# First two heads of a pair turn all four probability tiles on TensorE; weight loads queued behind turned tiles; an output product and two splits moved

## The chip, the cores and the metric

One core of one Trainium2 chip (trn2) runs the program. The metric is the device time of one execution in microseconds. The kernel before takes 1582.4 us, the median of three runs (1581.63 to 1583.71).

## The reference

Four batches of 512 rows by 512 columns pass through two layers. Layer 0 is a cross attention with one head, then a linear layer whose weights are rounded to -1, 0 or 1 times a scale. Layer 1 is a cross attention with 16 query heads over 8 groups of keys and values, then a gated MLP of which two of four neighbouring values are kept. The change lies in the attention of layer 1 alone:

```python
q = (text_hidden @ Wq).reshape(B, T_text, N_HEADS, HEAD_DIM).transpose(0, 2, 1, 3)
k = (vision_tokens @ Wk).reshape(B, T_vis, N_KV_HEADS, HEAD_DIM).transpose(0, 2, 1, 3)
v = (vision_tokens @ Wv).reshape(B, T_vis, N_KV_HEADS, HEAD_DIM).transpose(0, 2, 1, 3)
scores = jnp.einsum('bhtd,bhsd->bhts', q, k) / scale
scores = jnp.where(mask, scores, -jnp.inf)
attn = jax.nn.softmax(scores, axis=-1)
out = jnp.einsum('bhts,bhsd->bhtd', attn, v)
out = out.transpose(0, 2, 1, 3).reshape(B, T_text, N_HEADS * HEAD_DIM)
return out @ Wo
```

## The kernel before

**Tiles.** Two batches form a pair; the two pairs run one after the other. All products are made with fp32r halves: an operand is split into a rounded high half (a copy on ScalarE) and the rest as a low half (a subtraction on VectorE or GpSimd), and a product is three matmuls (`products`, `three`). A tile has 128 partitions and 512 columns, four tiles make the 512 rows of a batch.

**Order.** The order of all steps is written out by hand in lists (`first_layers_order`, `group_order`, `last_group_order`, `mlp_order`). Each engine walks through the same list (`run`) and does, in that order, what the step asks of it. Steps in brackets: T (transpose one tile of probabilities on TensorE, `turn4`, four transposes against the identity, L744, then copy L967 and subtraction L1064), S (scores of one tile of the next head, then the VectorE pass with mask and minimum L1157 and the exp on ScalarE L949), RS (reciprocal on VectorE L1167 and normalisation on GpSimd L661), PV (probabilities by V, L868, accumulated over four tiles in one bank), Q, K, V (projections, L719), Y (output product of both heads with Wo, added to x on VectorE L1202), WK, WV, WQ, WO (splits of freshly loaded weights: copy L1030 on ScalarE, subtraction L672 on GpSimd).

**Heads.** A group of keys has two query heads and two batches, so four heads are done per group, 32 per pair. `head` lays out one of them: its own T and PV steps interleaved with the S and RS steps of the head that follows, with the slots g0 to g5 for other work. `group_order` fills these slots. Seven of the eight groups go through it, in twos (even and odd), and the middle ones in a loop; the eighth is `last_group_order`.

**Turned tiles.** Of the four probability tiles of a head two (j = 0, 1) are turned by T. The other two are turned in blocks of 32 by VectorE's STREAM_TRANSPOSE (TZ, L1182), one head ahead, then stored to DRAM and read back in another order (`turn_blocks`, two stores and two reads per head). ScalarE copies them (TD, L972), and VectorE and GpSimd make the low half of one tile each (TL, L1174 and L679). These are used by the third and fourth PV. In the last group all four tiles go through T.

**Engine order.** ScalarE puts off the exp of a score tile until the next step that isn't S or RS (`exps`). The SP queue issues, per two groups: tiles of heads 0 to 2, a wait for the split of WO, a load of Wo, a wait for WQ's, loads of Wq with Wk and of Wv, tiles of heads 3 to 6, the same for the next weights, tiles of head 7.

The step that orders a head (L122):

```python
return [t[0], s[0], t[1], s[1], *g0, v[0], n[0], s[2], *g1, v[1], n[1], ("TD", 0), s[3], ("TD", 1), n[2], *g2,
        n[3], ("TL", 0), ("TL", 1), *tz, *g3, v[2], *g4, v[3], *g5]
```

Of the kernel before, what the change touches and what calls it, by code (L numbers as in the profile page):

```python
# [30 lines left out]
NT = S // P  # L31
KD, KC = D // P, C // P
GROUPS, HPG, DH = 8, 2, 128
# [4 lines left out]
TURNED = 2  # L38
# [53 lines left out]
def first_layers_order(first):  # L92
# [8 lines left out]
    else:  # L101
# [9 lines left out]
        n[0][0][1], s[0][0][3], xt[1][2], n[0][0][2], n[0][0][3], xt[1][3], ("V", 1, 0), ("TZ", 0, 0), ("TZ", 0, 1),  # L111
# [3 lines left out]
def head(b, h, ahead, g0, g1, g2, g3, g4, g5, turn=True):  # L115


    *ahead, odd = ahead
    t, v = [("T", b, h, j) for j in range(NT - TURNED)], [("PV", b, h, j, odd) for j in range(NT)]
    s, n = [("S", *ahead, i) for i in range(NT)], [("RS", ahead[1], ahead[0], i) for i in range(NT)]  # L120
    tz = [("TZ", ahead[1], q) for q in range(TURNED)] if turn else []
    return [t[0], s[0], t[1], s[1], *g0, v[0], n[0], s[2], *g1, v[1], n[1], ("TD", 0), s[3], ("TD", 1), n[2], *g2,  # L122
            n[3], ("TL", 0), ("TL", 1), *tz, *g3, v[2], *g4, v[3], *g5]


def group_order(first, odd, turn=True):


    y = [[("Y", b, i) for i in range(NT)] for b in (0, 1)]
    yp = [[]] * NT if first else [[t] for t in y[1]]  # L130
    k1 = [] if first else [("K", 1)]
    v1 = [[], []] if odd else [[] if first else [("V", 1, 0)], [("V", 1, 1)]]
    v0, wv = ([[("V", 0, 0)], [("V", 0, 1)]], [("WV",)]) if odd else ([[], []], [])
    o = head(0, 0, (0, 1, odd), [], k1, v1[0], [("Q", 1, 0)], v1[1], [*yp[0], ("WK",), *wv])
    o += head(0, 1, (1, 0, odd), [], yp[1], yp[2], [("Q", 1, 1)], [("WQ", 0)], [*yp[3], ("WO", 0)])
    o += head(1, 0, (1, 1, odd), [("WO", 1)], [("WQ", 1), ("K", 0)], [y[0][0]], [("Q", 0, 0)], [], [y[0][1]])
    o += head(1, 1, (0, 0, odd), [], v0[0], [y[0][2]], [("Q", 0, 1)], v0[1], [y[0][3]], turn)
    return o
# [134 lines left out]
TURNS = (GROUPS - 1) * 2 * HPG  # L273


def build(nc, x_in, xt_in, ctxt_in, mask_in, wqk0_in, bqk0_in, w0t_in, b0_in,
# [5 lines left out]
    with ExitStack() as es:  # L282
# [180 lines left out]
        def stand(eng):  # L463


            eng.nop(nofuse=True)
# [4 lines left out]
        def _(sp):  # L471
# [38 lines left out]
            def turn_blocks(pair, k, n):  # L510

                turns, heads = n + pair * TURNS, n + pair * GROUPS * HPG * 2
# [6 lines left out]
                for q in range(TURNED):  # L519
# [3 lines left out]
                                 blocks[k][q].rearrange("a q n -> q a n")).then_inc(turn_landed[q], 16)  # L523

            for pair in range(PAIRS):
# [47 lines left out]
                with sp.Fori(0, GROUPS // 2 - 1) as two:  # L573
                    split = sp.snap(two * W_TWO + w_base)
                    n = sp.snap(two * 8)
                    for k in range(3):
                        turn_blocks(pair, k % 2, n + k)
                    sp.wait_ge(w_split, split + 8)
                    stand(sp)
                    load_wo(two, 1)  # L580
                    sp.wait_ge(w_split, split + 9)
                    stand(sp)
                    load_qk(two + 1, 0)
                    load_v(two + 1)
                    for k in range(3, 7):
                        turn_blocks(pair, k % 2, n + k)
                    sp.wait_ge(w_split, split + 14)
                    stand(sp)
                    load_wo(two + 1, 0)
                    sp.wait_ge(w_split, split + 15)  # L590
                    stand(sp)
                    load_qk(two + 1, 1)
                    turn_blocks(pair, 1, n + 7)
                for k in range(3):
                    turn_blocks(pair, k % 2, 3 * 8 + k)
                sp.wait_ge(w_split, w_base + 3 * W_TWO + 8)
                load_wo(GROUPS // 2 - 1, 1)
                turn_blocks(pair, 1, 3 * 8 + 3)
# [707 lines left out]
```

## Time and profile before

| | |
|---|---|
| median of three runs | 1582.4 us |
| the profiled execution's own time | 1584.03 us |
| its span, first to last instruction | 1582.2 us |
| PE busy | 1539.9 us, 97% |
| VectorE (DVE), ScalarE (ACT), GpSimd (POOL) busy | 1025.0, 769.4, 696.1 us |
| mean granted clock of TensorE | 0.997 |
| STREAM_TRANSPOSE L1182 | 112, 1.09 us each |
| stores and reads of turned tiles | 112 and 112 |

PE is the engine that is busy nearly always, so the time is read off PE's timeline: its work and the few places where it waits. A line of a timeline has the start in us, the length in us, engine, line of the kernel, operation, what it writes and reads, and how many instructions are merged; a bracket at the end is the idle time before it and what released it. The layer-1 attention of pair 0 runs from 92.8 us. In the timelines L744 is a T step, L868 a PV step, and L719 everything else that goes through `products`.

### The profile page before, as it was taken

What the parts mean: (1) busy time and instruction counts of PE and PEld (TensorE: products, weight loads), DVE (VectorE), ACT (ScalarE), POOL (GpSimd) and SP (SyncE); (2) the same over time, 40 slices, a digit from 0 to 9 for tenths busy, and PEclk for the clock granted to TensorE, in tenths of its full rate; (3) what the DMA queues carried; (4) which work ended last, traced back from release to release, by engine and by line L of the source; (5) the groups of instructions that cost most, each with busy time, mean ns of one, the idle gap of its engine ahead of it and who ended that gap; (6) DMA issues with size and microseconds to landing.
All of it is one profiled execution on the core that took longest, in us unless ns stands there. A gap on an engine that the chain in (4) does not pass through costs nothing.

```text
span 1582.2 us, 22807 instructions
## 1 busy us (share of the span) xinstructions
PE 1539.9 (97%) x7260; PEld 1257.2 (79%) x7260; DVE 1025.0 (65%) x2071; ACT 769.4 (49%) x1480; POOL 696.1 (44%) x624
## 2 busy tenths in 40 slices
PE   9989999999999999999999899999999999999998
PEld 7767887787878788888877678877878778888886
DVE  7867777777776463445567777776777675535534
ACT  6565565555555442232446655554555554332321
POOL 4534544444443263453444544443552451742632
PEclk9999999999999999999999999999999999999999
DMA  5013322332221120220230233322332210210201
GB/s 199 32 59 126 103 90 100 111 103 84 96 90 41 54 81 14 67 66 14 86 135 17 94 104 111 117 81 84 116 109 81 67 67 27 80 54 27 66 0 53
DMA packets 95343, 122.81 MB, mean 78 GB/s; under 512 B 5648, under 2 KB 63504, under 8 KB 95120
## 3 DMA queue, kind: packets, MB, share of 16 engines
q1 hardware_dynamic: 94960, 120.35, 23.1%
q8 instruction: 46, 0.75, 0.2%
q10 hardware_dynamic: 288, 1.31, 0.2%
q14 instruction: 49, 0.40, 0.1%
HBM read 88.08 MB, written 33.55 MB: 77 GB/s over the span
## 4 chain that ended last, share of the span: by engine, by line
PE 66%; POOL 12%; issue 8%; ACT 6%; DVE 6%; DMA 1%; POOLq 0%; DVEq 0%; ACTq 0%; SPq 0%
PE bank L719 44%; PE bank L905 10%; PE bank L868 7%; POOL area L672 4%; POOL prob L661 3%; POOL area L679 3%; PE bank L744 3%; ACT prob L949 2%; DVE prob L1157 1%; PE bank L738 1%; PE bank L827 1%; ACT xn L992 1%; ACT area L972 1%; DVE area L1064 1%; ACT area L967 1%
## 5 line engine op out<-in xcount | busy, mean ns | idle before, releaser
L719 PE MATMUL bank<-xt,area 128*128 128x512 f32 x2304 | 538.2, 390 | 1.8 <-DVE prob L1209 1.4
L719 PE MATMUL bank<-area 128*128 128x512 f32 (+1 forms) x2160 | 523.9, 380 | 3.7 <-DVE area L1064 1.4
L719 PEld LDWEIGHTS bank<-xt,area 128*128 128x128 f32 x2304 | 431.1, 188 | 92.3 <-DVE prob L1209 2.2
L719 PEld LDWEIGHTS bank<-area 128*128 128x128 f32 x2160 | 374.5, 190 | 71.8 <-DVE area L1064 2.3
L661 POOL TENSOR_SCALAR prob<-prob,srec,any_valid 128x512 f32<-128x512 f32 x256 | 213.2, 835 | 398.6 <-DVE srec L1167 395.5
L672 POOL TENSOR_TENSOR area<-raw,area 128x512 fp32r<-128x512 f32 (+2 forms) x136 | 222.3, 1643 | 155.7 <-ACT area L1030 155.2
L868 PE MATMUL bank<-area,v_all 128*128 128x512 f32 x768 | 224.5, 402 | 21.2 <-DVE area L1064 7.8
L1064 DVE TENSOR_TENSOR area<-bank,area 128x512 fp32r<-128x512 f32 x256 | 174.8, 689 | 95.9 <-ACT area L1003 42.9
L949 ACT ACTIVATE prob<-prob,smin 128x512 f32<-128x512 f32 x256 | 184.4, 720 | 75.7 <-DVE smin L1157 74.2
L683 POOL TENSOR_TENSOR area<-prob,area 128x512 fp32r<-128x512 f32 x64 | 110.8, 1763 | 237.6 <-ACT area L1045 237.6
L1209 DVE TENSOR_TENSOR prob<-bank,xn 128x512 f32<-128x512 f32 x64 | 44.3, 691 | 255.3 <-ACT xn L1034 252.8
L868 PEld LDWEIGHTS bank<-area,v_all 128*128 128x128 f32 x768 | 137.0, 188 | 70.9 <-POOL area L679 27.3
L1157 DVE CUSTOM_DVE_ANT_0 prob<-bank,mask_add 128x512 f32<-128x512 f32 x256 | 174.7, 685 | 23.1 <-PE bank L719 16.8
L905 PE MATMUL bank<-area 128*128 128x512 f32 x768 | 178.0, 390 | 0.8 <-POOL area L683 0.8
L905 PEld LDWEIGHTS bank<-area 128*128 128x128 f32 x768 | 143.9, 188 | 32.1 <-POOL area L683 2.1
L1202 DVE TENSOR_TENSOR x<-bank,x 128x512 f32<-128x512 f32 x192 | 128.8, 688 | 39.9 <-PE bank L719 22.5
L1182 DVE STREAM_TRANSPOSE turned<-prob 128x512 f32<-128x512 f32 x112 | 117.2, 1085 | 45.2 <-POOL prob L661 45.2
L1034 ACT ACTIVATE xn<-bank 128x512 f32<-128x512 f32 x64 | 38.2, 596 | 217.5 <-PE bank L719 217.5
L967 ACT ACTIVATE area<-bank 128x512 fp32r<-128x512 f32 x160 | 94.6, 596 | 95.9 <-PE bank L744 80.2
L1003 ACT ACTIVATE area<-bank 128x512 fp32r<-128x512 f32 x96 | 57.0, 594 | 135.9 <-PE bank L719 135.9
L1030 ACT ACTIVATE area<-raw 128x512 fp32r<-128x512 f32 (+2 forms) x136 | 100.0, 749 | 24.2 <-DMA raw<-in_L_ffn_w_gate_up 12.8
L1045 ACT ACTIVATE area<-prob 128x512 fp32r<-128x512 f32 x64 | 40.0, 633 | 100.7 <-DVE prob L1259 100.7
(86 smaller groups left out, 1350.1 us busy)
## 6 DMA issues: line engine op xcount, KB each, us to landing
blocks<-turned SPq DMA_DIRECT2D x112, 256.0 KB, 2.0
area<-blocks SPq DMA_DIRECT2D x112, 256.0 KB, 2.9
raw<-in_L_ffn_w_gate_up SPq DMA_DIRECT2D x32, 512.0 KB, 3.5
raw<-in_L_xattn_Wqk SPq DMA_DIRECT2D x16, 640.0 KB, 4.6
raw<-in_L_xattn_Wo SPq DMA_DIRECT2D x16, 512.0 KB, 3.6
raw<-in_L_ffn_w_down SPq DMA_DIRECT2D x16, 512.0 KB, 3.6
raw<-in_x_cols SPq DMA_DIRECT2D x8, 512.0 KB, 6.6
x<-in_x SPq DMA_DIRECT2D x4, 1024.0 KB, 8.1
```

Of the source, the lines that this page charges most:

```text
L661: pool.tensor_scalar(prob[:, u, i, :], prob[:, u, i, :], srec[:, u, i:i + 1], any_valid[:, b:b + 1], ALU.mult, ALU.mult).then_inc(norm_don ...
L672: pool.tensor_tensor(dst[1], src, dst[0].bitcast(F32), ALU.subtract)\
L683: pool.tensor_tensor(h_t[1][:, e[1], r], h_f[:, r, :], h_t[0][:, e[1], r].bitcast(F32), ALU.subtract).then_inc(h_split, 1)
L719: last = nc.tensor.matmul(dst, w, m, start=(k, i) == (0, 0), stop=(k, i) == (len(pairs) - 1, 2))
L868: last = nc.tensor.matmul(o_ps[:, :], w, m, start=(j, k) == (0, 0), stop=(j, k) == (NT - 1, 2))
L905: last = nc.tensor.matmul(bank[RINGS["yf"][at["yf"] % 4]][:, :], w, v, start=(k, m) == (0, 0), stop=(k, m) == (NR - 1, 2))
L949: nc.scalar.activation(prob[:, u, i, :], prob[:, u, i, :], ACT.Exp, bias=smin[:, u, i:i + 1], scale=-1.0, accum_out=ssum[:, u, i:i + 1]).t ...
L967: nc.scalar.activation(dst[0], src, ACT.Copy).then_inc(hi_done, 1)
L1064: V.tensor_tensor(dst[1], src, dst[0].bitcast(F32), ALU.subtract).then_inc(bump, amount)
L1157: V.tensor_tensor_reduce(out=prob[:, u, i, :], in0=score_ps[at["s"] % 2][:, :], in1=mask_add[:, b, :], scale=1.0, scalar=MIN_START, op0=AL ...
L1182: V.transpose(turned[q].rearrange("p (c i r) -> p c i r", c=4, i=NT), src)\
L1202: V.tensor_tensor(x[:, b, i, :], src, x[:, b, i, :], ALU.add).then_inc(taken[ring], 1)
```

## The change

Heads 0 and 1 of a pair (`brought` false) turn all four tiles with T steps in a new order; their TZ, TD and TL steps, stores and reads are gone, 104 tiles instead of 112 go through DRAM. In the odd groups the first output product of the previous group's batch 1 moves from the end of the first head to the place ahead of its Q. The splits WK and WV move from the end of the first head of every group to the second head, behind its S1. On the SP queue the weight loads come after one more head's tiles, and the first two groups are written out ahead of the loop.

```diff
-        n[0][0][1], s[0][0][3], xt[1][2], n[0][0][2], n[0][0][3], xt[1][3], ("V", 1, 0), ("TZ", 0, 0), ("TZ", 0, 1),
+        n[0][0][1], s[0][0][3], xt[1][2], n[0][0][2], n[0][0][3], xt[1][3], ("V", 1, 0),
     ]
-def head(b, h, ahead, g0, g1, g2, g3, g4, g5, turn=True):
+def head(b, h, ahead, g0, g1, g2, g3, g4, g5, brought, turn):
     *ahead, odd = ahead
-    t, v = [("T", b, h, j) for j in range(NT - TURNED)], [("PV", b, h, j, odd) for j in range(NT)]
+    t, v = [("T", b, h, j) for j in range(NT)], [("PV", b, h, j, odd) for j in range(NT)]
     s, n = [("S", *ahead, i) for i in range(NT)], [("RS", ahead[1], ahead[0], i) for i in range(NT)]
     tz = [("TZ", ahead[1], q) for q in range(TURNED)] if turn else []
+    if not brought:
+        return [t[0], s[0], t[1], s[1], *g0, v[0], t[2], n[0], s[2], *g1, v[1], t[3], n[1], s[3], *g2, n[2], v[2], n[3],
+                *g3, *tz, v[3], *g4, *g5]
     return [t[0], s[0], t[1], s[1], *g0, v[0], n[0], s[2], *g1, v[1], n[1], ("TD", 0), s[3], ("TD", 1), n[2], *g2,
             n[3], ("TL", 0), ("TL", 1), *tz, *g3, v[2], *g4, v[3], *g5]
@@ -131,10 +135,11 @@
     k1 = [] if first else [("K", 1)]
     v1 = [[], []] if odd else [[] if first else [("V", 1, 0)], [("V", 1, 1)]]
     v0, wv = ([[("V", 0, 0)], [("V", 0, 1)]], [("WV",)]) if odd else ([[], []], [])
-    o = head(0, 0, (0, 1, odd), [], k1, v1[0], [("Q", 1, 0)], v1[1], [*yp[0], ("WK",), *wv])
-    o += head(0, 1, (1, 0, odd), [], yp[1], yp[2], [("Q", 1, 1)], [("WQ", 0)], [*yp[3], ("WO", 0)])
-    o += head(1, 0, (1, 1, odd), [("WO", 1)], [("WQ", 1), ("K", 0)], [y[0][0]], [("Q", 0, 0)], [], [y[0][1]])
-    o += head(1, 1, (0, 0, odd), [], v0[0], [y[0][2]], [("Q", 0, 1)], v0[1], [y[0][3]], turn)
+    early, late = (yp[0], []) if odd else ([], yp[0])
+    o = head(0, 0, (0, 1, odd), [], k1, [*v1[0], *early], [("Q", 1, 0)], v1[1], late, not first, not first)
+    o += head(0, 1, (1, 0, odd), [("WK",), *wv], yp[1], yp[2], [("Q", 1, 1)], [("WQ", 0)], [*yp[3], ("WO", 0)], not first, True)
+    o += head(1, 0, (1, 1, odd), [("WO", 1)], [("WQ", 1), ("K", 0)], [y[0][0]], [("Q", 0, 0)], [], [y[0][1]], True, True)
+    o += head(1, 1, (0, 0, odd), [], v0[0], [y[0][2]], [("Q", 0, 1)], v0[1], [y[0][3]], True, turn)
     return o
...
-TURNS = (GROUPS - 1) * 2 * HPG
+HEADS = GROUPS * 2 * HPG
+BROUGHT = HEADS - 2 * HPG - 2
...
-                turns, heads = n + pair * TURNS, n + pair * GROUPS * HPG * 2
+                turns, heads = n + (pair * BROUGHT - 2), n + pair * HEADS
                 for q in range(TURNED):
...
+            def two_groups(pair, two, w_base, first):
+
+                split, n = two * W_TWO + w_base, two * 8
+                if not first:
+                    split, n = sp.snap(split), sp.snap(n)
+                for k in range(2 if first else 0, 4):
+                    turn_blocks(pair, k % 2, n + k)
+                sp.wait_ge(w_split, split + 8)
+                stand(sp)
+                load_wo(two, 1)
+                sp.wait_ge(w_split, split + 9)
+                stand(sp)
+                load_qk(two + 1, 0)
+                load_v(two + 1)
+                for k in range(4, 8):
+                    turn_blocks(pair, k % 2, n + k)
+                sp.wait_ge(w_split, split + 14)
+                stand(sp)
+                load_wo(two + 1, 0)
+                sp.wait_ge(w_split, split + 15)
+                stand(sp)
+                load_qk(two + 1, 1)
...
-                with sp.Fori(0, GROUPS // 2 - 1) as two:
-                    split = sp.snap(two * W_TWO + w_base)
-                    n = sp.snap(two * 8)
-                    for k in range(3):
-                        turn_blocks(pair, k % 2, n + k)
-                    sp.wait_ge(w_split, split + 8)
-                    stand(sp)
-                    load_wo(two, 1)
-                    sp.wait_ge(w_split, split + 9)
-                    stand(sp)
-                    load_qk(two + 1, 0)
-                    load_v(two + 1)
-                    for k in range(3, 7):
-                        turn_blocks(pair, k % 2, n + k)
-                    sp.wait_ge(w_split, split + 14)
-                    stand(sp)
-                    load_wo(two + 1, 0)
-                    sp.wait_ge(w_split, split + 15)
-                    stand(sp)
-                    load_qk(two + 1, 1)
-                    turn_blocks(pair, 1, n + 7)
-                for k in range(3):
+                two_groups(pair, 0, w_base, True)
+                with sp.Fori(1, GROUPS // 2 - 1) as two:
+                    two_groups(pair, two, w_base, False)
+                for k in range(4):
                     turn_blocks(pair, k % 2, 3 * 8 + k)
                 sp.wait_ge(w_split, w_base + 3 * W_TWO + 8)
                 load_wo(GROUPS // 2 - 1, 1)
-                turn_blocks(pair, 1, 3 * 8 + 3)
```

## Rows read from the trace of the kernel before

**Rows 1.** The page: busy time, share of the span and instructions of each engine.
```profile
PE 1539.9 (97%) x7260; PEld 1257.2 (79%) x7260; DVE 1025.0 (65%) x2071; ACT 769.4 (49%) x1480; POOL 696.1 (44%) x624
```

**Rows 2.** Waits of PE: who waited for whom, us in total, times, longest.
```profile
PE bank L868 <- POOL area L679: 7.6, 9, 0.9
```

**Rows 3.** Timeline of PE: heads 0 to 2 of pair 0, one of pair 1.
```profile
92.78 0.65 PE L744 MATMUL bank<-ident,prob 128*128 128x128 f32 x4
...
96.84 0.93 PE L868 MATMUL bank<-area,v_all 128*128 128x512 f32 x3 [1.29 <-DVE area L1064]
...
104.10 0.95 PE L868 MATMUL bank<-area,v_all 128*128 128x512 f32 x3 [1.56 <-DVE area L1174]
...
117.29 0.96 PE L868 MATMUL bank<-area,v_all 128*128 128x512 f32 x3 [0.93 <-POOL area L679]
118.09 0.60 PE L744 MATMUL bank<-ident,prob 128*128 128x128 f32 x4
...
120.78 0.92 PE L868 MATMUL bank<-area,v_all 128*128 128x512 f32 x3
...
886.68 0.95 PE L868 MATMUL bank<-area,v_all 128*128 128x512 f32 x3 [1.30 <-DVE area L1174]
```

**Rows 4.** Timeline of PE: head 4, from its S3, and head 5.
```profile
150.06 0.84 PE L719 MATMUL bank<-area 128*128 128x512 f32 x3
150.74 2.88 PE L719 MATMUL bank<-xt,area 128*128 128x512 f32 x12
...
155.36 0.96 PE L868 MATMUL bank<-area,v_all 128*128 128x512 f32 x3 [0.92 <-POOL area L679]
...
157.54 0.60 PE L744 MATMUL bank<-ident,prob 128*128 128x128 f32 x4
...
159.81 0.85 PE L868 MATMUL bank<-area,v_all 128*128 128x512 f32 x3
...
167.99 1.75 PE L868 MATMUL bank<-area,v_all 128*128 128x512 f32 x6
```

**Rows 5.** Timeline of ScalarE: copies of turned tiles (L967, L972) and exps (L949).
```profile
94.89 0.60 ACT L967 ACTIVATE area<-bank 128x512 fp32r<-128x512 f32 x1 [0.82 <-PE bank L744]
...
113.76 0.71 ACT L949 ACTIVATE prob<-prob,smin 128x512 f32<-128x512 f32 x1
...
124.91 1.14 ACT L972 ACTIVATE area<-area 128x512 fp32r<-128x512 f32 x2
...
132.81 0.60 ACT L967 ACTIVATE area<-bank 128x512 fp32r<-128x512 f32 x1 [1.21 <-PE bank L744]
...
134.78 0.72 ACT L949 ACTIVATE prob<-prob,smin 128x512 f32<-128x512 f32 x1 [0.24 <-DVE smin L1157]
```

**Rows 6.** Timeline of VectorE: transposes, subtraction of T0, first score pass.
```profile
116.12 2.09 DVE L1182 STREAM_TRANSPOSE turned<-prob 128x512 f32<-128x512 f32 x2 [0.77 <-POOL prob L661]
...
119.93 0.69 DVE L1064 TENSOR_TENSOR area<-bank,area 128x512 fp32r<-128x512 f32 x1 [0.32 <-ACT area L967]
...
133.44 0.69 DVE L1064 TENSOR_TENSOR area<-bank,area 128x512 fp32r<-128x512 f32 x1 [0.38 <-ACT area L967]
134.05 0.68 DVE L1157 CUSTOM_DVE_ANT_0 prob<-bank,mask_add 128x512 f32<-128x512 f32 x1
```

**Rows 7.** Timeline of GpSimd: last normalisation of head 1's stretch, the two splits.
```profile
114.93 1.06 POOL L661 TENSOR_SCALAR prob<-prob,srec,any_valid 128x512 f32<-128x512 f32 x1 [0.57 <-DVE srec L1167]
...
157.34 1.98 POOL L672 TENSOR_TENSOR area<-raw,area 128x256 fp32r<-128x256 f32 x2 [2.03 <-ACT area L1030]
```

**Rows 8.** The page: DMA issues, KB each, median us to landing.
```profile
raw<-in_L_xattn_Wqk SPq DMA_DIRECT2D x16, 640.0 KB, 4.6
```

**Rows 9.** Busy time and granted clock (PEclk, behind POOL) of a stretch.
```profile
core 0: us, PE busy (x) PEld busy (x) DVE busy (x) ACT busy (x) POOL busy (x), PEclk, DMA share, GB/s
314.00:318.00 4.00, 4.00 (x12) 3.17 (x11) 1.71 (x6) 1.58 (x5) 0.77 (x1) 0.57 0.00 0
```

**Rows 10.** Timeline of PE where the loop begins its second round.
```profile
313.17 0.97 PE L868 MATMUL bank<-area,v_all 128*128 128x512 f32 x3 [2.25 <-DVE area L1064]
313.98 3.79 PE L719 MATMUL bank<-area 128*128 128x512 f32 x9
```

## The prediction

> **What bounds the kernel now.** I read the page's line of busy time first: TensorE (PE) is busy for 97% of the span [rows 1]. A removed PE wait is therefore worth its length, and added PE work costs its length, unless another engine is late in that stretch. Next I read who PE waits for. Nearly all of it is at line 868, the product of the probabilities with V; nine of its waits are for GpSimd's L679, the low half of a tile that went through DRAM [rows 2]. The timeline of PE says where these waits are. One ends in the first head of every odd group: the row at 155.36 [rows 4] is the first of six alike, 0.92 to 0.94 us, the last near 1160. Two more stand in the second head of a pair (117.29 [rows 3] and its like in pair 1), and one small one makes nine. The first head of a pair also waits 1.29 us at its first product and 1.56 us at its third [rows 3]. I number heads from the start of a pair: head 0 starts at 92.78, head 2 at 118.09, head 4 is the first of an odd group, head 5 starts at 157.54.
>
> A wait costs more than its idle entry, because the next matmuls start on an empty pipe: from 150.06 to 150.74 three products take 0.68 us, so twelve take 2.72; in head 4 the last product (PV3) could have followed the third at once, but Q from 150.74 and then PV2 give 150.74 + 2.72 + 0.68 = 154.14, against 155.36 [rows 4]. That is 1.2 us for an entry of 0.92.
>
> **Part 1: four tiles turned on TensorE in heads 0 and 1.** Per pair this removes four DVE STREAM_TRANSPOSEs (2.09 us per two), four stores, four reads, four ScalarE copies, two subtractions each on DVE and GpSimd. It adds four T steps (16 transposes), with a copy and a subtraction each. The price on PE comes from head 5: 157.54 to 159.81 holds two T and two score tiles, 2.27 us; less 2 x 0.68 leaves 0.91, so 0.45 us for a T step [rows 4]. Eight steps are 3.6 us in all.
>
> The Trainium skill ("VectorE: DVE Perf Modes", section "The three transpose paths") lists a 128x128 bf16 transpose at 390 ns on TensorE against 311 ns for the VectorE's 32x32 blocks, which speaks against the move. By it the 32 added transposes would take an estimated 12.5 us. The rows give 0.45 us for four f32 ones, back to back, so here the page's figure is not the price.
>
> PE work alone says that head 0 gains its two waits (2.85 us idle, about 3.3 with the refills), head 1 its 0.93 and a small one before it (about 1.5), and each pays 0.9. But I expect another chain to be late. In the new order, ScalarE does exp(S1) before it copies T2; VectorE subtracts T2 before it reduces scores S2; ScalarE does exp(S2) before it copies T3, and T3 stands before S3 in the same way. Steady rows give the links: copy 132.81 to subtraction 133.44, 0.63 us; to the score pass 134.05, 0.61; to exp 134.78, 0.73; exp takes 0.71 and the reading of its sum about 0.09 more (my estimate from how these follow one another), 0.80 [rows 5, 6]. With 0.08 for the reciprocal between (an estimate too), one turn is 2.86 us, and there are two turns.
>
> Head 0: T1's copy starts at 94.89 [rows 5], exp(S1) 1.97 later at 96.86, exp(S3) two turns later at 102.58. From exp to the normalisation on GpSimd is 113.76 to 114.93, 1.17 us, and that takes 1.06 [rows 5, 7]. So the probabilities of head 1 are ready at 104.8, which is 12.05 us after head 0 began. PE alone would be there at about 104.6. Head 1 has 1.4 us less on PE (no V product), so PE arrives early and waits: by the same chain it takes 11.95 us, where PE alone needs about 10.1. Head 2 then starts at 116.8 instead of 118.09, after a new PE wait of about 1.7 us.
>
> Part of this is lost again. The two transposes for head 2 still go through VectorE; before they began 1.19 us after the last normalisation (114.93 to 116.12) [rows 6, 7]. Now that normalisation starts at 115.7, so they run from 116.9 to 119.0, with the output subtraction (0.61) behind them, and the subtraction of head 2's T0 starts at 119.6 against 119.93 before [rows 6]. Its PV0 follows 0.85 later (119.93 to 120.78), at 120.4 [rows 3, 6]. **Gain at that point: 0.4 us in pair 0**; in pair 1, whose wait at PV2 was 1.30 instead of 1.56 [rows 3], 0.15. Together 0.55. From both sides: PE's own sum gives +3.0 per pair, and a chain longer by 0.5 per head gives -0.6. I take the chain's value, since all its links have rows. Head 2's tiles are transposed 0.8 us later; ScalarE takes them at 124.91 without an idle entry [rows 5], moved to 124.5. Store and read (2.0 and 2.9 us, 0.5 to issue each) end near 124: hidden by half a microsecond, and 0.5 us lost if not.
>
> **Part 2: output product Y(1,0) ahead of Q in heads 4, 12, 20.** Nothing is added. Y is six products, 1.36 us. Now Q starts at 150.74 + 1.36 = 152.1, PV2 at 154.8, PV3 at 155.5. The GpSimd subtraction must be ready by then: VectorE's add of Y stands ahead of the last reciprocal and delays it by about 0.25 us (my estimate, the difference between the end of that add and of the exp), so PV3 can start at 155.36 + 0.25 = 155.6. The wait shrinks to 0.1. Head 5 starts at 156.4 instead of 157.54. Its PV0 doesn't gain as much: VectorE's transposes (2.06) start 0.25 later than before, Q's subtraction stands behind them, and the first scores of head 5 need that Q. They begin near 157.15, 0.3 late, and PV0 comes at 159.05 against 159.81 [rows 4]. **0.75 us for each of six, 4.5 us.** Bounds: the full 1.2 (7.2 us) if VectorE is not late; 0.2 each if the wait only moves to PV0. Head 5, which has always had two Y products ahead of Q, shows the pattern works: its PV2 and PV3 follow without an idle entry [rows 4].
>
> **Part 3: splits of WK (and WV) moved behind S1 of the next head.** GpSimd has 1.98 us of them, the ScalarE copies come before; until now they ran across the seam of two heads [rows 7]. They are moved past T0, T1 and exp(S0) on ScalarE and now stand ahead of the first normalisation on GpSimd. That one comes up to 2 us later, the following two catch up, the last is on time by nearly nothing. Cost 0, covered by the wait of the last normalisation for scores that PE makes late. If the cover is gone it is up to 2.0 us per odd group. First needed by K(0) a head later.
>
> **Part 4: weight loads behind one more turned head.** The waits for w_split and the WO, WQK and WV loads behind them now follow the fourth (eighth) head's tiles; the fourth's are read in once head 2 has given up its output tile, near the start of head 3 (118.09 plus some 14 us), so the loads start near 134 and land about 4.6 us later [rows 8], 138.5, with a first use by WK's split at 160 in head 5. Cost 0 with 20 us of cover. Nothing is gained either: no PE wait is put down to these transfers.
>
> **Sum.** 0.55 + 4.5 = 5.05 us. The profiled span of 1582.2 becomes 1577.1. That execution took 1584.03 in all, 1.6 above the median of 1582.4, so the forecast of the median is 1582.4 - 5.05 = **1577.3 us**.
>
> **Rivals.**
> (a) *PE is the only bound*: all targeted waits go and only the T steps are paid: 2 x 3.0 - 0.25 + 6 x 1.2 = 12.9 us, 1569.5. For it: PE at 97%. Against: the in-order chain above. 0.13.
> (b) *The wait moves*: Y's early place hands the wait to the next head's PV0, 0.2 each: 0.55 + 1.2, 1580.7. For it: the transposes on VectorE start no earlier than before. 0.22.
> (c) *Slower: the splits push the last normalisation of head 5*. All 2.0 us of GpSimd work is late there, 6 x (2.0 - 0.75) = 7.5 us more, less 0.55: 1589.3. It decides once the last normalisation slips over 0.75 us; half of it gives 1583. Against it: GpSimd is busy for 44% of the span [rows 1]. 0.10.
> (d) *The clock falls at the new wait.* After the 2.25 us idle at 313.17, PE's granted clock is 0.57 for 314 to 318 us, most of that stretch at the lower level of 1.2 GHz, and nine products are busy for 3.79 us, about 3.58 without the drain, instead of 9 x 0.227 = 2.04 [rows 9, 10]. In head 2 the new wait of 1.7 us and one of 1.3 us stand close together. One fall per pair costs 1.5 each: 1580.4. Against: head 0's 1.29 and 1.56 us had none. 0.07.
> The Trainium skill ("TensorE: Matmul & The Clock Gate", "What's actually happening") says the throttled clock is the default and activity releases it. By that rule shortening idle could as well cancel a fall; the loop's wait is untouched, so this kernel should keep its two.
> Forecast as worked out, 1575 to 1579.2 mostly: 0.48.
>
> **Numbers.** About 0.2%, 3.2 us, is what a measurement of this kernel can tell from no change. Faster by more (below 1579.2): the forecast and (a), less the forecast's own upper tail, 0.60. Within: (b), (d) and that tail, 0.29. Slower: (c) and mishaps of its kind, 0.11. Range: from near (a), leaving out its far end, to the milder half of (c): 1571.0 to 1583.5.
>
> **What would show it.** Of the changed kernel: head 0 and head 1 about 12 us each; a wait at head 2's T0 for L661 (1.7 us) and at its PV0 (about 1.3); the waits at 104.10 and 117.29 gone; no line 679 wait over 0.2 in heads 4, 12, 20, and each of these heads 0.7 to 1.2 us shorter; 104 instead of 112 STREAM_TRANSPOSEs; the granted clock unbroken at head 2. Wrong if head 1 takes 10 us (then a), if head 5's PV0 stands at its old distance from head 4's start (then b), or if L679 waits appear in heads 5, 13, 21 (then c).

## The result

The changed kernel takes **1576.1 us**, the median of six runs (1575.77 to 1577.89), against 1582.66 us for the kernel before (six runs, 1581.41 to 1583.71). By the medians that is 6.6 us. The ratio on record, which is not the plain quotient of the two medians, is 0.9966 with a 95% interval of 0.9956 to 0.9976, so 0.34% or 5.4 us, between 3.8 and 7.0. The forecast was 1577.3, a gain of 5.05 us. The profiled execution took 1576.19 us, its span is 1574.3, 7.9 us below the span of before.

The page of the changed kernel, busy time and share of the span, the counterpart of [rows 1]. Line numbers are higher by 11 than before: L879 is PV (was L868), L755 a T step (was L744), L730 the other products.

```profile
PE 1539.7 (98%) x7292; PEld 1259.8 (80%) x7292; DVE 1019.7 (65%) x2067; ACT 766.0 (49%) x1480; POOL 688.7 (44%) x620
```

Its waits of PE (who waited for whom, us in total, times, longest), the counterpart of [rows 2]:

```profile
PE bank L879 <- DVE area L1075: 6.7, 8, 1.9
PE bank L755 <- POOL prob L672: 3.0, 4, 1.0
...
PE bank L879 <- POOL area L690: 0.6, 2, 0.4
```

PE was busy 1539.9 us [rows 1] and is busy 1539.7. That doesn't make the 32 added transposes free: the profile of before has one more stretch at the lower clock (below), which lengthens its busy time. Of the two kernels with a written-out loop further down, which have no such stretch in the attention, the changed one is busy 1538.2 us and the one of before 1536.3, 1.9 us less. The nine waits for the low half made by GpSimd, 7.6 us [rows 2], have shrunk to two of 0.6 us together, 0.17 us in head 14 of pair 0 and 0.41 us in head 27 of pair 1.

Timeline of PE in heads 0 to 2 of pair 0, the counterpart of [rows 3]. The first row is T0 of head 0.

```profile
92.56 0.66 PE L755 MATMUL bank<-ident,prob 128*128 128x128 f32 x4
...
95.17 0.85 PE L879 MATMUL bank<-area,v_all 128*128 128x512 f32 x3
...
104.38 0.60 PE L755 MATMUL bank<-ident,prob 128*128 128x128 f32 x4
...
114.22 0.84 PE L879 MATMUL bank<-area,v_all 128*128 128x512 f32 x3
116.07 0.66 PE L755 MATMUL bank<-ident,prob 128*128 128x128 f32 x4 [1.00 <-POOL prob L672]
...
119.61 0.94 PE L879 MATMUL bank<-area,v_all 128*128 128x512 f32 x3 [1.06 <-DVE area L1075]
```

Both waits of head 0 are gone. In their place stand two new ones, at head 2's first transpose and at its PV0. The stretch from T0 of head 0 to PV0 of head 2 is 27.05 us; it was 28.00 (92.78 to 120.78).

Timeline of PE in heads 4 and 5, the counterpart of [rows 4]:

```profile
148.94 2.20 PE L730 MATMUL bank<-area 128*128 128x512 f32 x9
150.98 2.88 PE L730 MATMUL bank<-xt,area 128*128 128x512 f32 x12
153.70 1.76 PE L879 MATMUL bank<-area,v_all 128*128 128x512 f32 x6
155.30 0.60 PE L755 MATMUL bank<-ident,prob 128*128 128x128 f32 x4
156.02 0.97 PE L730 MATMUL bank<-area 128*128 128x512 f32 x3
...
157.96 0.86 PE L879 MATMUL bank<-area,v_all 128*128 128x512 f32 x3
```

S3 and Y now stand ahead of Q (nine products in one row), PV2 and PV3 follow without idle time (six in one row), and the heavy wait is gone. What remains is that S0 starts 0.72 us after T0, where 0.35 is normal.

**Where the 7.9 us of the two spans lie.** I took the length of every head, from the first T0 to the next, out of both timelines. All the heads not named in the table agree within 0.1 us, but for head 27 of pair 1.

| stretch | before | changed | gain in pair 0 | gain in pair 1 |
|---|---|---|---|---|
| heads 0, 1, 2 (pair 0) | 14.24, 11.07, 14.09 | 11.82, 11.69, 14.96 | 0.93 | 0.68 |
| heads 4, 5 (pair 0) | 13.18, 13.41 | 12.07, 13.80 | 0.72 | 0.71 |
| heads 12, 13 (pair 0) | 13.23, 13.42 | 12.07, 13.93 | 0.65 | 0.64 |
| heads 20, 21 (pair 0) | 13.22, 13.45 | 12.04, 13.99 | 0.64 | 0.63 |
| head 16, second round of the loop | 18.97 | 16.94 | 2.03 | 0.26 |

The heads of the first four lines give 5.6 us. Head 27 of pair 1 takes 0.3 us more, for the new wait of 0.41 us. The profiles of all five kernels that turn four tiles and keep the loop have it, and none of the other seven, so it belongs to the edits' price; why it stands there was not traced. That leaves 5.3 us for the edits. With the last line, and 0.2 that the work ahead of the attention took less, this is the whole difference within 0.1 us. The last line, 2.3 us, is no edit: head 16 is touched only by a split that moved out of it. Its row is the loop's second round [rows 9, 10]. Granted clock of the changed kernel in the 4 us that follow the wait, in pair 0 and in pair 1 (PEclk behind POOL):

```profile
311.00:315.00 4.00, 4.00 (x21) 3.38 (x21) 2.73 (x9) 3.15 (x8) 0.90 (x2) 1.00 0.00 0
...
1088.00:1092.00 4.00, 4.00 (x11) 3.13 (x12) 2.38 (x8) 1.63 (x4) 0.77 (x1) 0.57 0.00 0
```

In pair 0 the clock stays at its higher level of 2.4 GHz after an idle time of 1.91 us; before, it fell there after 2.25 us [rows 9]. In pair 1 it fell after 1.77 us. So the clock held after the longer idle time and was lost after the shorter one. The 18 such places in the nine profiles with a loop (listed at the end) show no order by length either, so I take this difference of the two profiles for chance.

### The profile page after: what moved, and what is told of

The parts are those of the page before. It is cut to its first block, busy times and chain, and to the rows that moved or that the text cites. A ratio compares the mean times of both kernels' runs of the same rounds, so it can differ in the third digit from the quotient of the medians.

```text
span 1574.3 us, 22737 instructions
## 1 busy us (share of the span) xinstructions
PE 1539.7 (98%) x7292; PEld 1259.8 (80%) x7292; DVE 1019.7 (65%) x2067; ACT 766.0 (49%) x1480; POOL 688.7 (44%) x620
## 3 DMA queue, kind: packets, MB, share of 16 engines
q1 hardware_dynamic: 89584, 116.15, 22.4%
## 4 chain that ended last, share of the span: by engine, by line
PE 67%; POOL 11%; issue 8%; DVE 7%; ACT 6%; DMA 0%; POOLq 0%; DVEq 0%; ACTq 0%
PE bank L730 45%; PE bank L916 10%; PE bank L879 7%; POOL area L683 4%; POOL prob L672 3%; PE bank L755 3%; POOL area L690 2%; DVE prob L1168 1%; PE bank L749 1%; PE bank L838 1%; ACT prob L960 1%; ACT xn L1003 1%; ACT area L978 1%; DVE area L1075 1%; DVE x L1213 1%
## 5 line engine op out<-in xcount | busy, mean ns | idle before, releaser
L730 PE MATMUL bank<-xt,area 128*128 128x512 f32 x2304 | 538.3, 390 | 1.8 <-DVE prob L1220 1.4
L730 PE MATMUL bank<-area 128*128 128x512 f32 (+1 forms) x2160 | 522.1, 379 | 4.7 <-DVE area L1075 1.4
L730 PEld LDWEIGHTS bank<-xt,area 128*128 128x128 f32 x2304 | 431.1, 188 | 92.5 <-DVE prob L1220 2.2
L730 PEld LDWEIGHTS bank<-area 128*128 128x128 f32 x2160 | 373.0, 189 | 72.2 <-issue 4.1
L1075 DVE TENSOR_TENSOR area<-bank,area 128x512 fp32r<-128x512 f32 x264 | 179.9, 689 | 104.5 <-ACT area L978 43.1
L879 PE MATMUL bank<-area,v_all 128*128 128x512 f32 x768 | 222.2, 400 | 9.7 <-DVE area L1075 6.7
L879 PEld LDWEIGHTS bank<-area,v_all 128*128 128x128 f32 x768 | 138.0, 188 | 55.3 <-POOL area L690 19.0
L978 ACT ACTIVATE area<-bank 128x512 fp32r<-128x512 f32 x168 | 99.2, 595 | 99.4 <-PE bank L755 83.7
L1193 DVE STREAM_TRANSPOSE turned<-prob 128x512 f32<-128x512 f32 x104 | 109.1, 1086 | 41.5 <-POOL prob L672 41.4
L1014 ACT ACTIVATE area<-bank 128x512 fp32r<-128x512 f32 x96 | 56.9, 593 | 141.5 <-PE bank L730 141.5
L755 PEld LDWEIGHTS bank<-ident,prob 128*128 128x128 f32 x608 | 74.7, 140 | 25.8 <-POOL prob L672 5.1
```

Of the source, the lines that this page charges most:

```text
L730: last = nc.tensor.matmul(dst, w, m, start=(k, i) == (0, 0), stop=(k, i) == (len(pairs) - 1, 2))
L755: last = nc.tensor.transpose(dst[:, i], src(i), ident[:, :])
L879: last = nc.tensor.matmul(o_ps[:, :], w, m, start=(j, k) == (0, 0), stop=(j, k) == (NT - 1, 2))
L978: nc.scalar.activation(dst[0], src, ACT.Copy).then_inc(hi_done, 1)
L1075: V.tensor_tensor(dst[1], src, dst[0].bitcast(F32), ALU.subtract).then_inc(bump, amount)
```

## The experiments

Each kernel ran in rounds beside the kernel before; ratios are to that one, on the same chip. The first four ran together, and their kernel before has a median of 1581.51 us (27 runs, 1579.01 to 1584.08).

**One part alone: the transposes.** From the changed kernel, with the orders of `group_order` and of the SP queue set back:

```diff
-    o = head(0, 0, (0, 1, odd), [], k1, [*v1[0], *early], [("Q", 1, 0)], v1[1], late, not first, not first)
+    o = head(0, 0, (0, 1, odd), [], k1, v1[0], [("Q", 1, 0)], v1[1], [*yp[0], ("WK",), *wv], not first, not first)
-    o += head(0, 1, (1, 0, odd), [("WK",), *wv], yp[1], ...
+    o += head(0, 1, (1, 0, odd), [], yp[1], ...
...
-                for k in range(2 if first else 0, 4):
+                for k in range(2 if first else 0, 3):
...
```

> Part 1 alone: heads 0 and 1 of a pair turn all four tiles on TensorE; the output product, the splits and the weight loads stay where they were. My theory (each part acts in its own stretch, and the rest of the gain of the changed kernel is TensorE's clock at the loop's second round): head 0 takes 11.8 us, head 1 11.7, head 2 15.0, so 0.8 us are gained per pair, 1.6 in all, and the waits of 0.92 us for GpSimd's low half in heads 4, 12, 20 are all there again. Span 1580 to 1581 if the clock falls in both pairs, 1578.5 if in one. Rival (the parts need each other, the freed queues give more than the heads show): 4 us or more.

Measured: 1579.88 us (11 runs), ratio 0.9991 (0.9982 to 1.0). Heads 0, 1, 2 take 11.81, 11.69, 14.97 us, as in the changed kernel, and head 4's wait is there again, as it was before:

```profile
152.16 0.98 PE L881 MATMUL bank<-area,v_all 128*128 128x512 f32 x3
154.05 0.96 PE L881 MATMUL bank<-area,v_all 128*128 128x512 f32 x3 [0.91 <-POOL area L692]
```

The theory holds: 1.6 us below the median of before. Outside heads 0 to 2, and apart from the loop's second round, only head 27 of pair 1 changed, by the 0.3 us named above.

**Parts 2 and 3 alone.** From the kernel before, Y(1,0) in front of Q in odd groups, WK and WV in the next head:

```diff
+    early, late = (yp[0], []) if odd else ([], yp[0])
-    o = head(0, 0, (0, 1, odd), [], k1, v1[0], [("Q", 1, 0)], v1[1], [*yp[0], ("WK",), *wv])
-    o += head(0, 1, (1, 0, odd), [], yp[1], ...
+    o = head(0, 0, (0, 1, odd), [], k1, [*v1[0], *early], [("Q", 1, 0)], v1[1], late)
+    o += head(0, 1, (1, 0, odd), [("WK",), *wv], yp[1], ...
```

> Parts 2 and 3 alone: Y(1,0) ahead of Q in the first head of odd groups, WK and WV behind S1 of the next head; heads 0 and 1 and the weight loads as before. Theory: 0.7 us for each of six odd groups, 4.0 us, heads 4 and 5 together 25.9 us instead of 26.6; with both clock falls 1578.4 for the median. Rival (b of the prediction, the wait moves): 1.2 us. Rival (the clock fall is avoided whenever the loop is reached at another time): 2 to 4 us more.

Measured: 1575.95 us (5 runs, 1574.64 to 1576.93), ratio 0.9961 (0.9947 to 0.9974). Heads 4 and 5 take 12.05 + 13.83 = 25.88 us, heads 12 and 13 25.98, as in the changed kernel. The heads explain 4.0 us; the median moved by 5.6. The clocks can account for the rest: of these five executions three have a mean clock of 1.0 and two of 0.999, while nine of the 27 of before have 0.997. The median of the three with 1.0 is 1575.85, that of the six of before with 1.0 is 1579.4, which is 3.6 us. The rival by which the wait would only move, 1.2 us, is out.

**Part 2 without part 3.** As the last one, but the splits stay at the end of the first head:

```diff
-    o = head(0, 0, (0, 1, odd), [], k1, [*v1[0], *early], [("Q", 1, 0)], v1[1], late)
+    o = head(0, 0, (0, 1, odd), [], k1, [*v1[0], *early], [("Q", 1, 0)], v1[1], [*late, ("WK",), *wv])
```

> Part 2 alone: Y(1,0) ahead of Q, WK and WV splits stay at the end of the first head, now without a Y product ahead of them. Theory (the splits' move only keeps ScalarE and GpSimd free at the seam): ScalarE's two copies (0.93 us) stand between the output copy and T0's copy of head 5, which is then some 0.5 us late, and PV0 of head 5 with it: the gain is 0.2 to 0.4 us per odd group instead of 0.7, 1.2 to 2.4 us in all. Rival (the splits' move costs, as rival c feared, or is neutral): 4 us as with both.

Measured: 1578.96 us (11 runs), ratio 0.9981 (0.9972 to 0.999). Head 4 keeps its 12.04 us, but head 5 takes 14.19, so 0.36 us are gained instead of 0.72. Over the six odd groups it is 2.4 us instead of the 4.0 of the kernel above. ScalarE at the seam of heads 4 and 5:

```profile
155.87 0.60 ACT L1010 ACTIVATE area<-bank 128x512 fp32r<-128x512 f32 x1 [1.00 <-PE bank L869]
156.36 0.93 ACT L1031 ACTIVATE area<-raw 128x256 fp32r<-128x256 f32 x2
157.19 1.25 ACT L968 ACTIVATE area<-bank 128x512 fp32r<-128x512 f32 x2
```

The copies of WK and WV (L1031) stand between the output copy and T0's copy (L968), which starts 1.5 us after its transposes began (155.67); in the changed kernel it is 0.7 (155.30 to 156.00). That is what part 3 is worth beside part 2: 0.2 to 0.4 us per odd group. Part 3 without part 2 was not run.

**Part 4 alone.** The kernel before, turned tiles of four heads ahead of the weight loads on the SP queue:

```diff
-                    for k in range(3):
+                    for k in range(4):
                         turn_blocks(pair, k % 2, n + k)
...
-                    for k in range(3, 7):
+                    for k in range(4, 8):
...
-                    turn_blocks(pair, 1, n + 7)
```

> Part 4 alone: weight loads one turned head later on the SP queue. Theory: no change within 0.5 us, no wait for weights anywhere, although the loads take longer to land (6.4 and 5.2 us instead of 4.6 and 3.6). Rival: the turned tiles come earlier and something of the 6.5 us is due to that: 1 us or more faster.

Measured: 1580.73 us (11 runs), ratio 0.9992 (0.9983 to 1.0001). No head of the attention outside 0 and 16 changed its length by more than 0.1 us. The loads take longer to land:

```profile
raw<-in_L_xattn_Wqk SPq DMA_DIRECT2D x16, 640.0 KB, 6.0
raw<-in_L_xattn_Wo SPq DMA_DIRECT2D x16, 512.0 KB, 5.0
```

It was 4.6 us for the first [rows 8] and 3.6 for the second; I had expected 6.4 and 5.2, which are the values of the changed kernel. No engine's wait for them shows in a head's length. The part is neutral by the heads; the ratio alone would allow a gain of up to 2.7 us.

The next four kernels ran together; their kernel before has 1581.05 us (16 runs).

**The chain in heads 0 and 1.** The changed kernel with the score tiles ahead of the transposed ones:

```diff
-        return [t[0], s[0], t[1], s[1], *g0, v[0], t[2], n[0], s[2], *g1, v[1], t[3], n[1], s[3], *g2, n[2], v[2], n[3],
+        return [t[0], s[0], t[1], s[1], *g0, v[0], s[2], n[0], t[2], *g1, v[1], s[3], n[1], t[3], *g2, n[2], v[2], n[3],
```

> The changed kernel, but in heads 0 and 1 of a pair S2 stands ahead of T2 and S3 ahead of T3 on every engine, so that the score passes no longer wait behind the copies. Chain theory: head 1's length of 11.7 us was set by exp, copy, subtraction and score pass taking turns; now it is bound by TensorE's own work, 10.1 to 10.5 us, and the wait of 1.0 us for GpSimd at the start of head 2 disappears. VectorE's transposes still stand ahead of T0's subtraction in head 2, so its PV0 waits longer (2 to 3 us instead of 1.06) and half of the gain is lost: 0.5 to 0.8 us per pair in all, 1 to 1.6 us faster than the changed kernel. Rival (head 1 is bound by something else, GpSimd's normalisations or the banks): head 1 stays at 11.5 or more and nothing is gained.

Measured: 1574.32 us (6 runs), ratio 0.9949 (0.9935 to 0.9964). Heads 0, 1, 2 take 11.79, 10.56, 15.59 us, together 37.94 against 38.47 of the changed kernel: 0.5 us per pair, 1.0 in all. The median is 1.5 us below the changed kernel's beside it (1575.84, below), where three of these six executions have a mean clock of 1.0 and none of that kernel's. Head 2 on PE:

```profile
115.03 0.60 PE L755 MATMUL bank<-ident,prob 128*128 128x128 f32 x4
115.91 0.95 PE L730 MATMUL bank<-area 128*128 128x512 f32 x3 [0.28 <-DVE area L1155]
...
119.20 0.94 PE L879 MATMUL bank<-area,v_all 128*128 128x512 f32 x3 [1.20 <-DVE area L1075]
```

The wait for GpSimd is gone and head 1 is 1.1 us shorter, with PE busy for 10.29 of its 10.57 us: the order had set its length, by exp, copy, subtraction and score pass taking turns. Half of it is lost again in head 2 on VectorE, as expected, though in two waits of 0.28 and 1.20 us and not in one of over 2.

**What head 5 still loses.** The changed kernel, with T1 ahead of S0 in the second head of odd groups:

```diff
+    start = [t[0], t[1], s[0], s[1]] if odd and (b, h) == (0, 1) else [t[0], s[0], t[1], s[1]]
-    return [t[0], s[0], t[1], s[1], *g0, v[0], n[0], s[2], ...
+    return [*start, *g0, v[0], n[0], s[2], ...
```

> The changed kernel, but the second head of odd groups does T1 ahead of S0, which fills the time in which S0 waits for Q's subtraction behind the transposes. Theory (that wait is what head 5 lost, 0.39 us in the first and 0.5 in the later ones): heads 5, 13, 21 take 13.4 to 13.5 us instead of 13.8 to 13.95, 2 to 2.5 us in all. Rival (VectorE is late in any case, PV0 waits for T0's subtraction and the score pass comes later): 0 to 0.5 us, with a new wait at PV0, or slower if exp(S0) comes later.

Measured: 1576.59 us (10 runs), ratio 0.997 (0.996 to 0.998). My theory was wrong, and the slower branch of the rival came true. Heads 5, 13 and 21 take 14.02 us and so became longer, by 0.2 in the first and less than 0.1 in the others. The first exp of head 5's score tiles starts at 158.80, where it was 158.06. VectorE there:

```profile
155.44 0.65 DVE L1156 SCALAR_TENSOR_TENSOR area<-bank,area 128x512 fp32r<-128x512 f32 x1
156.27 1.89 DVE L1076 TENSOR_TENSOR area<-bank,area 128x512 fp32r<-128x512 f32 x3 [0.18 <-ACT area L1021]
158.07 0.68 DVE L1169 CUSTOM_DVE_ANT_0 prob<-bank,mask_add 128x512 f32<-128x512 f32 x1
```

And PE, from PV0:

```profile
157.71 0.93 PE L880 MATMUL bank<-area,v_all 128*128 128x512 f32 x3
158.82 1.42 PE L731 MATMUL bank<-area 128*128 128x512 f32 x5 [0.18 <-DVE smin L1169]
```

S0 no longer waits, but VectorE, behind its transposes, goes from Q's subtraction through three more with hardly a pause, and S2 waits for the score bank that the late pass must free. I read the wait of S0 as the visible end of a VectorE that runs late. What the run shows is that taking it away by this order of PE gains nothing.

**The loop's second round.** The changed kernel with the attention loop written out on all engines but the DMA queue:

```diff
-                with eng.Fori(1, GROUPS // 2 - 1) as g:
-                    before = cnt.loop(eng.snap(g - 1), PER_TWO)
-                    steps(group_order(False, False) + group_order(False, True), pair)
-                cnt.after_loop(before, PER_TWO, GROUPS // 2 - 2)
+                for g in range(1, GROUPS // 2 - 1):
+                    steps(group_order(False, False) + group_order(False, True), pair)
```

> The changed kernel with the attention loop of two rounds written out for all engines but the DMA queue. Theory (the wait of 1.8 to 2.25 us at head 16 is VectorE's instructions arriving late after the jump back, and the clock falls only behind it): head 16 takes 14.75 us instead of 16.9 or 18.5 in both pairs, 2.2 us each without the fall and 3.8 with it; 1571 to 1572, and a spread between executions below 1 us since the falls are gone. Rival (the arrival of instructions is a matter of their count, not of the jump): the waits stay or stand elsewhere, no gain.

Measured: 1569.56 us (5 runs, 1568.94 to 1569.85), ratio 0.9921 (0.9905 to 0.9936): 6.3 us below the changed kernel beside it and faster than the 1571 to 1572 that I expected. Head 16 takes 14.72 and 14.76 us. VectorE at the start of that head in the changed kernel:

```profile
306.09 0.69 DVE L1213 TENSOR_TENSOR x<-bank,x 128x512 f32<-128x512 f32 x1
309.49 0.69 DVE L1075 TENSOR_TENSOR area<-bank,area 128x512 fp32r<-128x512 f32 x1 [2.71 <-issue]
```

PE at the same place in the written-out kernel:

```profile
307.27 0.94 PE L728 MATMUL bank<-area 128*128 128x512 f32 x3
308.05 0.85 PE L877 MATMUL bank<-area,v_all 128*128 128x512 f32 x3
308.73 2.20 PE L728 MATMUL bank<-area 128*128 128x512 f32 x9
```

"issue" is idle time for which the profile has no releaser, 2.71 us right behind the jump back. Without the jump it is gone, PE doesn't wait and the clock doesn't fall. That the instructions come late is the natural reading of it, but was not measured by itself, and the edit also takes away the loop's own bookkeeping (`cnt.loop`, `snap`). Whether every jump costs as much is open: the gated MLP runs in a loop of two rounds too, with no such entry, but VectorE waits 3 to 5 us at a time for ScalarE there, and a late arrival would be hidden. The expectation also said that the clock falls only behind this wait. Two of the profiles above show otherwise (see the part on the clock).

**The changed kernel once more,** beside these:

> The changed kernel once more, beside the three others and the kernel before on one chip, to have its executions with their clocks. Theory: executions fall into groups by how many of the two loop rounds begin with a clock fall, about 1.6 us apart, and the median lies 4 to 6.5 us below the kernel before.

Measured: 1575.84 us (6 runs, 1575.46 to 1576.31), ratio 0.9961 (0.9948 to 0.9975): 5.2 us by the medians, 6.2 by the ratio. All six show a mean clock of 0.999, and the profiled one has one fall, in pair 0. The groups 1.6 us apart did not come: three executions lie at 1575.5 and three at 1576.2 to 1576.3. The kernel before shows such groups instead: of its 27 runs beside the first four kernels the six fastest, 1579.0 to 1580.0, have 1.0, and of the ten from 1582.1 to 1584.1 nine have 0.997. Its profile has two falls in the loop.

**Both orders together.** The written-out loop with scores first:

> Both of the orders that gained, in one kernel: the attention loop written out and, in heads 0 and 1, S2 and S3 ahead of T2 and T3. Theory (they act in different heads and add up): 0.5 us per pair below the written-out kernel's 1569.6, so 1568.5. Rival (written out, the heads are bound by other waits and the gain is gone): 1569.6.

Measured: 1568.94 us (5 runs, 1568.88 to 1569.45), ratio 0.991 (0.9895 to 0.9924). Heads 0, 1, 2 take 11.79, 10.55, 15.62, together 0.5 us less than in the written-out kernel. By the heads the two orders add up; the median lies 0.6 us below 1569.56, between theory and rival, and the two did not run beside each other. This is the fastest of all, 13.4 us below the kernel before that ran beside it (1582.37, 9 runs).

**The change weighed without the loop.** The kernel before with the same edit of the loop:

> The kernel before with its attention loop written out, to weigh the change without the lottery of the clock at the loop's second round. Theory (the heads' lengths are the whole gain): before without falls (1579.2) less two loop waits of 2.2 us gives 1574.8, and the changed kernel written out (1569.6) stands 5.3 us below it, which is 1.6 us of heads 0 to 2 and 4.0 us of heads 4, 5, 12, 13, 20, 21, less a wait of 0.3 us. Rival (part of the measured 6.5 us is a clock effect of the change itself): a difference of 4 or less, or of 6.5.

Measured: 1576.81 us (5 runs, 1576.13 to 1576.93), ratio 0.9957 (0.9942 to 0.9972). The difference to the changed kernel written out is 7.2 us by the times themselves, and 5.9 if each is held against the kernel before that ran beside it (5.6 and 11.5 below by the medians; 5.7 by the ratios). By the heads of the two profiles it is 6.4: heads 0 to 2 give 0.98 and 1.03, the six pairs of odd heads 4.4. I had expected 5.3, and by the rival 4 or less or 6.5, by a clock effect of the change. The number lies at the rival's 6.5, but neither of the two profiles has a fall in the attention, so the clock isn't the reason. Head 0 of this kernel takes 14.29 us, and in other executions of the old order between 13.74 and 14.49: its third product waits behind tiles from DRAM (in pair 0 of before ScalarE's two copies of them stand idle 0.62 and 0.51 us for the DMA). That their landing differs from one execution to the next is my reading of this spread. So the first part's worth varies with the execution, by some tenths.

## Why the prediction was right

**What bounds the kernel: right.** PE's waits were the thing to count. The edits gave 5.3 us by the profiles, where 5.05 was worked out. One reading was too strong: not nearly all of PE's waiting is at line 868 but 18.6 of about 35 us; the rest stands mostly outside the attention of layer 1. That the sum comes so near is partly luck: part 1 gave 1.05 us more than its term, parts 2 and 3 gave 0.5 less, and head 27 took 0.3.

**Part 1: the mechanism right in head 1, two terms too dear.** I forecast 0.55 us for both pairs, 1.6 were measured. The chain through exp, copy, subtraction and score pass is there on ScalarE, in head 0 (first five rows) and in head 1:

```profile
94.67 0.60 ACT L978 ACTIVATE area<-bank 128x512 fp32r<-128x512 f32 x1 [0.82 <-PE bank L755]
...
96.64 0.72 ACT L960 ACTIVATE prob<-prob,smin 128x512 f32<-128x512 f32 x1 [0.60 <-DVE smin L1168]
97.27 0.19 ACT L960 ACTIVATION_READ_ACCUMULATOR prob<-prob,smin 128x1 f32 x1
97.36 0.58 ACT L978 ACTIVATE area<-bank 128x512 fp32r<-128x512 f32 x1
99.36 0.72 ACT L960 ACTIVATE prob<-prob,smin 128x512 f32<-128x512 f32 x1 [1.43 <-DVE smin L1168]
...
111.33 0.72 ACT L960 ACTIVATE prob<-prob,smin 128x512 f32<-128x512 f32 x1 [1.42 <-DVE smin L1168]
...
114.06 0.72 ACT L960 ACTIVATE prob<-prob,smin 128x512 f32<-128x512 f32 x1 [1.43 <-DVE smin L1168]
```

From T1's copy to exp(S1) is 1.97 us, as worked out; a turn is 2.72, where I had 2.86 (my links add up to 2.85). The estimated 0.08 for the reciprocal is in it (98.58 to 98.65 on VectorE), but the exp holds ScalarE for 0.72, not 0.80: the copy behind it doesn't wait for the reading of the sum. In head 0 the chain doesn't bind: the last normalisation ends at 104.03, and T0 of head 1 starts at 104.38 without idle time, with PE busy for 11.75 of the head's 11.82 us. PE's own work sets that head, and my figure for PE alone (104.6 from 92.78) was the right one there. In head 1 the chain binds, and its two turns are 0.27 us of error. The other term is GpSimd's last normalisation. In heads 0 and 1 it follows two others, all three together:

```profile
113.60 2.41 POOL L672 TENSOR_SCALAR prob<-prob,srec,any_valid 128x512 f32<-128x512 f32 x3 [1.95 <-DVE srec L1178]
```

so 0.80 us each, not 1.06 as in [rows 7]. Against both stands that T1's copy comes 2.27 us after the start of head 1, not 2.11 as in head 0. The result: head 1 takes 11.7 us instead of 11.95, and the wait at head 2 is 1.00 us idle, 1.7 forecast. The new wait at PV0 behind the transposes came with 1.06 us, 1.3 forecast. Transposes run from 116.15, forecast 116.9.

**Part 2: right to 0.1 us per group.** 0.75 us per odd group forecast, 0.72 and 0.71 in the first, 0.63 to 0.65 in the other two. The low half of GpSimd is ready in time, and what stays is the late VectorE. I put that on the scores waiting for Q. The run with T1 first took that wait away and gained nothing, which leaves VectorE's queue behind the transposes as the likely cause.

**Part 3: cost 0 was right, but the move was needed.** The last normalisation of head 5 comes on time by 0.15 us, "by nearly nothing" as forecast:

```profile
160.84 1.30 POOL L683 TENSOR_TENSOR area<-raw,area 128x512 fp32r<-128x512 f32 x1 [0.84 <-ACT area L1041]
162.12 2.28 POOL L672 TENSOR_SCALAR prob<-prob,srec,any_valid 128x512 f32<-128x512 f32 x3
164.55 1.06 POOL L672 TENSOR_SCALAR prob<-prob,srec,any_valid 128x512 f32<-128x512 f32 x1 [0.15 <-DVE srec L1178]
```

The first comes late and the others catch up. Rival (c) is out, though only just. What I did not see is that the splits at their old place would have cost 1.6 of the 4.0 us of parts 2 and 3.

**Part 4: right,** no effect.

**The clock: not in the sum.** I wrote that the loop's two falls would stay. They come or don't by the execution (8 of 18 places in nine profiles), about 1.7 us each (head 16 lasts 18.4 to 19.0 us with one, 16.6 to 17.3 without), and three runs of before were too few to see it. Of the 6.6 us of the medians, 5.3 are the edits' by the heads and the rest can be this; beside other kernels, where all six executions of the changed one had a mean clock of 0.999, it was 5.2. Rival (d), a fall at head 2, did not come true: the clock held behind the idle times of 1.00 and 1.06 us in every profile that has them. Idle times of that size are not harmless everywhere, though. PE at the start of pair 1, and the stretch behind it, in the run with part 1 alone:

```profile
803.08 1.06 PE L751 MATMUL bank<-ident,prob 128*128 128x128 f32 x8 [0.83 <-POOL prob L671]
805.18 1.79 PE L751 MATMUL bank<-ident,prob 128*128 128x128 f32 x8 [1.04 <-DVE area L1077]
...
805.40:808.90 3.50, 3.50 (x14) 2.98 (x13) 1.71 (x3) 2.48 (x5) 1.17 (x2) 0.51 0.42 144
```

The granted clock is 0.51 there, and apart from the last two microseconds of the span this is that profile's only fall. The run with part 2 alone has its only one at the same place (804.33). The same two idle times stand in all twelve profiles, and in the other ten the clock held. So a mean clock of an execution doesn't say where it fell. Rival (a) would have needed a head 1 of 10 us, rival (b) a head 5 that gives all back.

## What to carry to other kernels

A wait removed on the bounding engine is worth its length only up to the next queue that is late: write the order of every engine's queue around the edit and add up its links, with durations taken from instructions that have the same neighbours. Before a difference of a few tenths of a per cent is given to an edit, compare the lengths of all the repeating stretches; one that no edit touches and that still differs shows the noise. A loop of two rounds can cost more than it saves: here writing it out gave 2.2 us per pair, and 1.7 more where the clock would have fallen.

## What the runs showed of the hardware

- At the loop's second round the granted clock fell after idle times of PE of 1.77 to 2.32 us in 8 of 18 places and stayed up after 1.61 to 2.24 us in the other 10. Nine products behind it are busy for 3.2 to 3.8 us with a fall, 2.2 without.
- At the start of pair 1 it fell in two of twelve profiles behind idle times of 0.83 and 1.04 us with eight transposes (1.06 us) between them; all twelve have both idle times.
- Behind the attention loop's jump VectorE stood still for 2.4 to 3.1 us in all 18 places; the profiles give no releaser for 15 of them and a copy of ScalarE for the other three. In the three profiles of written-out kernels it did not, although the program was longer.
- GpSimd's normalisation of a tile takes 0.77 to 0.81 us, but about 1.06 where VectorE subtracts the read-back tile beside it (L1185, two inputs in SBUF): 51 times in the profile of the changed kernel. Where the two overlap by no more than 0.14 us it takes 0.77. In heads 0 and 1, which lack that subtraction, it takes 0.80. This was seen, not isolated by an experiment.
- A ScalarE copy starts right behind an exp (0.72 us) and doesn't wait for the reading of the exp's sum to end (0.19 us, from 97.27, the copy from 97.36).
